# A six-stage decoder: weight loads issued from two queues, and 64-row matmul tiles for scores and residuals in the first self attention

**Profiler page.** How to read it: one execution, slowest core, us unless ns; L and a number is a source line. 1 busy time by engine, 2 the same in 40 slices (tenths; PEclk the granted TensorE clock), 3 DMA queues, 4 the chain that set the end, 5 groups by cost and what they waited for, 6 DMA issues and landing times. The chain is left out here.

```text
span 5615.1 us, 113002 instructions
## 1 busy us (share of the span) xinstructions
PE 4734.6 (84%) x38113; PEld 3573.6 (64%) x38113; DVE 2942.3 (52%) x12817; ACT 2929.2 (52%) x6767; POOL 1851.3 (33%) x2230
## 2 busy tenths in 40 slices
PE   5899999996896899996599999958888885888794
PEld 3677777775554677774477777746666652555563
DVE  3666666673563344442344444437777772455224
ACT  1867677673564333331255555527777771445333
POOL 1666666664111244444111222101222221111443
PEclk6999999997898899998699999979999996999897
DMA  1000000000112111111388888833333322000224
GB/s 28 1 9 9 9 9 7 7 5 8 42 35 53 32 34 35 34 35 31 93 194 194 192 191 196 191 84 97 96 93 95 99 67 86 24 29 30 61 62 136
DMA packets 648520, 383.53 MB, mean 68 GB/s; under 512 B 276195, under 2 KB 633995, under 8 KB 647696
## 3 DMA queue, kind: packets, MB, share of 16 engines
q1 hardware_dynamic: 639088, 359.47, 24.9%
q0 software_dynamic: 8864, 16.83, 1.0%
HBM read 236.79 MB, written 141.19 MB: 67 GB/s over the span
## 5 line engine op out<-in xcount | busy, mean ns | idle before, releaser
L2564 ACT ACTIVATE xa_E<-xa_E,xa_neg_max 128x256 f32<-128x256 f32 x1024 | 436.9, 501 | 21.4 <-DVE xa_neg_max L2637 21.0
L2633 DVE CUSTOM_DVE_ANT_0 xa_E<-xa_scores,xa_mask 128x256 f32<-128x256 f32 x1024 | 371.9, 420 | 66.2 <-PE xa_scores L2498 64.4
L663 ACT ACTIVATE sa_probs<-sa_scores,sa_minus_top 128x64 f32<-128x64 f32 x1536 | 386.1, 342 | 0.2
L2145 ACT ACTIVATE sa_E<-sa_E,sa_top 128x256 f32<-128x256 f32 x512 | 218.3, 497 | 273.6 <-DVE sa_top L2215 273.6
L2484 PE MATMUL xa_turned<-xa_ident,xa_E 128*128 128x128 f32 x2048 | 286.1, 278 | 37.7 <-ACT xa_E L2564 26.8
L461 POOL TENSOR_TENSOR sa_kept<-sa_probs,sa_chosen 128x512 f32<-128x512 f32 x192 | 244.0, 1271 | 216.3 <-ACT sa_probs L663 206.5
L1477 POOL TENSOR_TENSOR ff_act<-ff_act,ff_masks 128x512 f32<-128x512 f32 x128 | 162.2, 1267 | 455.3 <-DVE ff_act L1645 455.3
L1638 DVE TENSOR_TENSOR ff_gate_up_second<-ff_gate_up_first,ff_change 128x512 f32<-128x512 f32 x128 | 88.0, 688 | 412.9 <-PE ff_change L1534 347.2
L763 DVE MATCH_REPLACE8 sa_chosen<-sa_top,sa_scores 128x64 f32<-128x64 f32 x1536 | 300.9, 209 | 0.3 <-issue 0.2
L2484 PEld LDWEIGHTS xa_turned<-xa_ident,xa_E 128*128 128x128 f32 x2048 | 227.9, 141 | 101.0 <-ACT xa_E L2564 64.8
L1051 DVE TENSOR_REDUCE ff_q_padded<-ff_scores 128x2 f32<-128x512 f32 x256 | 165.2, 688 | 220.0 <-PE ff_scores L1032 219.0
(11 more groups left out here) (532 smaller groups left out, 13435.3 us busy)
## 6 DMA issues: line engine op xcount, KB each, us to landing
xa_mask<-in_mask_Bx16xSxS_ff_dram SPq DMA_DIRECT2D x256, 256.0 KB, 3.0
rpe_q_rows<-sa_rows_out SPq DMA_DIRECT2D x64, 512.0 KB, 3.7
rpe_k_rows<-sa_rows_out SPq DMA_DIRECT2D x64, 512.0 KB, 5.4
sa_sums<-rpe_sums SPq DMA_DIRECT2D x64, 512.0 KB, 4.8
sa_bq<-rpe_q_rows SPq DMA_DIRECT2D x192, 94.0 KB, 4.2
sa_bk<-rpe_k_rows SPq DMA_DIRECT2D x192, 94.0 KB, 4.2
rpe_sums<-sa_E SPq DMA_DIRECT2D x384, 47.0 KB, 2.1
ff_x<-act SPq DMA_DIRECT2D x48, 256.0 KB, 3.4
```

The source lines that it names most:

```text
L663: ins = nc.scalar.activation(e[:, n % 2, k * NK:(k + 1) * NK], sS[:, n % 3, k * NK:(k + 1) * NK], ACT.Exp, bias=nb[:, n % 2, k:k + 1], sca ...
L2145: ins = nc.scalar.activation(E[:, 4 * (m % 2) + a, t, :], E[:, 4 * (m % 2) + a, t, :], ACT.Exp, bias=top[:, m % 2, a, t:t + 1])
L2564: ins = nc.scalar.activation(e, e, ACT.Exp, bias=ntop[:, n % 4, i, t:t + 1], scale=1.0)
L2633: nc.vector.tensor_tensor_reduce(out=E[:, n % 6, t, :], in0=s_bank[n % 4][:, t * S:(t + 1) * S], in1=mask[:, g % 4, i, t, :], scale=1.0, s ...
```

**Old kernel.**

| what | before |
|---|---|
| median of 3 runs | 5614.97 us (5612.78 to 5617.26) |
| profiled execution, own time | 5616.89 us |
| its span | 5615.1 us |
| TensorE busy | 4734.6 us (84%) |
| TensorE weight load busy | 3573.6 us (64%) |
| VectorE busy | 2942.3 us (52%) |
| ScalarE busy | 2929.2 us (52%) |
| GpSimd busy | 1851.3 us (33%) |
| mean granted TensorE clock | 0.922 of full speed |

**Computes.**

```python
q = (x @ Wq.T + bq).reshape(-1, TOTAL, K_DIM)        # TOTAL = 48, K_DIM = 16
q = _ln(q, gq, bq_ln)
key = key / jnp.linalg.norm(key, axis=-1, keepdims=True)
scores = jnp.einsum('bnd,nkd->bnk', q, key)          # 64 keys for each head
_, topi = jax.lax.top_k(flat, TOP_K)                 # TOP_K = 8
sc = jax.nn.softmax(flat + -1000000.0 * mask, axis=-1).reshape(scores.shape)
out = jnp.einsum('bnk,nkd->bnd', sc, value)
out = out + q @ Wres.T + bres
out = out @ Wmem.T + bmem                            # 64 values for each head
...
```

**Change tried.**

`load_weights` splits the loads over two queues, even ones issued by SyncE and odd ones by ScalarE. The first `plain` loads of a stage are issued without waiting for zeroed tiles, and tiles in `late` are zeroed by VectorE. In the second self attention, loads that go to whole tiles come first. In the first self attention one score step now covers two ticks (both token halves) with 64-row matmuls: each of the two row halves holds 4 heads and writes 256 columns of its own PSUM bank. In `mixed` the value matmuls of 128 rows come first, then the residual matmuls, which use the 64 rows that hold the 32 that are not zero, upper and lower half in turn. The scores leave PSUM in one copy for two ticks, and the v heads in two copies for one.

```diff
             pool.wait_ge(done, 1)
 
 
-def load_weights(nc, sc, ident, zeroed, loads, turned):
-
-
-
-
-    s_zero, s_load = sc.sem("w_zeroed"), sc.sem("w_loaded")
+def load_weights(nc, sc, ident, zeroed, loads, turned, plain=0, late=()):
+
+
+    s_zero, s_late, s_load = sc.sem("w_zeroed"), sc.sem("w_late"), [sc.sem(f"w_loaded{i}") for i in range(2)]
     s_tr, s_ev = sc.sem("w_transposed"), [sc.sem(f"w_evacuated{i}") for i in range(2)]
     with ExitStack() as ctx:
         slots = [ctx.enter_context(nc.psum_tensor(f"{sc.prefix}_wt{i}", [P, 512], F32)) for i in range(8)]
         with nc.Block() as block:
+            def issue(eng, i):
+                for n in range(i, len(loads), 2):
+                    if zeroed and n >= plain and n - 2 < plain:
+                        eng.wait_ge(s_zero, len(zeroed))
+                    eng.dma_start(*loads[n]).then_inc(s_load[i], 16)
+
             @block.gpsimd
             def _(pool):
                 for t in zeroed:
                     nc.gpsimd.memset(t, 0.0).then_inc(s_zero, 1)
+                pool.wait_ge(s_zero, len(zeroed))
 
             @block.sync
             def _(sp):
-
-                if zeroed:
-                    sp.wait_ge(s_zero, len(zeroed))
-                for dst, src in loads:
-                    sp.dma_start(dst, src).then_inc(s_load, 16)
-                sp.wait_ge(s_load, 16 * len(loads))
+                issue(sp, 0)
+                for i in range(2):
+                    sp.wait_ge(s_load[i], 16 * len(range(i, len(loads), 2)))
 
             @block.tensor
             def _(pe):
                 if turned:
-
-                    pe.wait_ge(s_load, 16 * len(loads))
+                    for i in range(2):
+                        pe.wait_ge(s_load[i], 16 * len(range(i, len(loads), 2)))
                 for n, (src, dst) in enumerate(turned):
                     p, f = src.shape[0], int(np.prod(src.shape[1:]))
                     if n >= 8:
@@ -179,14 +181,18 @@
 
             @block.vector
             def _(dve):
+                for t in late:
+                    nc.vector.memset(t, 0.0).then_inc(s_late, 1)
                 for n in range(0, len(turned), 2):
                     src, dst = turned[n]
                     p, f = src.shape[0], int(np.prod(src.shape[1:]))
                     dve.wait_ge(s_tr, n + 1)
                     nc.vector.tensor_copy(dst, slots[n % 8][0:f, 0:p]).then_inc(s_ev[0], 1)
+                dve.wait_ge(s_late, len(late))
 
             @block.scalar
             def _(act):
+                issue(act, 1)
                 for n in range(1, len(turned), 2):
...
-        rep, e, em, sS = (sc.sb(n, [P, k, 8 * NK]) for n, k in (("chosen", 2), ("probs", 2), ("kept", 3), ("scores", 3)))
+        rep, e, em = (sc.sb(n, [P, k, 8 * NK]) for n, k in (("chosen", 2), ("probs", 2), ("kept", 3)))
+        sS = sc.sb("scores", [P, 2, NT, 8 * NK])
...
-        score = [sc.ps(f"score{i}") for i in range(2)]
+        score = sc.ps("score", (P, 2, 512))
...
-            def scores(n):
-                b, c, t = n // NS, n % NS // 2, n % 2
+            def scores(m):
+
+                b, c = m // QC, m % QC
                 pe.wait_ge(s_qT, 3 * b + c // 2 + 1)
-                if n >= 2:
-                    pe.wait_ge(s_sS, n - 1)
-                nc.tensor.matmul(score[n % 2][:, :], qT[:, b % 2, c, t * P:(t + 1) * P], kblk[:, c % 4, :], start=True, stop=True).then_inc(s_sc, 1)
+                if m >= 1:
+                    pe.wait_ge(s_sS, m)
+                for t in range(NT):
+                    for i in range(2):
+                        r = slice(64 * i, 64 * i + 64)
+                        ins = nc.tensor.matmul(score[:, i, S * t:S * t + S], qT[r, b % 2, c, t * P:(t + 1) * P], kblk[r, c % 4, S * i:S * i + S],
+                                               start=True, stop=True)
+                ins.then_inc(s_sc, 1)
...
-                for a in range(4):
+                cells = [(t, a) for t in range(NT) for a in (0, 2, 1, 3)] if c in (2, 3) else [(0, a) for a in (0, 2, 1, 3)]
+                for t, a in cells:
+                    tok = slice(t * P, (t + 1) * P)
                     if c in (2, 3):
-                        for t in range(NT):
-                            to, tok = slice(512 * t + a * P, 512 * t + (a + 1) * P), slice(t * P, (t + 1) * P)
-                            nc.tensor.matmul(o[:, to], wT[:, 4 * c + a, tok], vblk[:, 4 * c + a, :], start=True, stop=False)
-                            ins = nc.tensor.matmul(o[:, to], qT[:, b % 2, c, tok], wr[:, a, :], start=False, stop=True)
+                        to = slice(512 * (a // 2) + S * t + P * (a % 2), 512 * (a // 2) + S * t + P * (a % 2) + P)
+                        nc.tensor.matmul(o[:, to], wT[:, 4 * c + a, tok], vblk[:, 4 * c + a, :], start=(t == 0 and a % 2 == 0), stop=False)
                     else:
-                        to = slice(a * S, (a + 1) * S)
-                        nc.tensor.matmul(o[:, to], vblk[:, (4 * c + a) % 16, :], wT[:, 4 * c + a, :], start=True, stop=False)
-                        ins = nc.tensor.matmul(o[:, to], wr[:, a, :], qT[:, b % 2, c, :], start=False, stop=True)
+                        nc.tensor.matmul(o[:, a * S:(a + 1) * S], vblk[:, (4 * c + a) % 16, :], wT[:, 4 * c + a, :], start=(a % 2 == 0), stop=False)
+                for t, a in cells:
+                    r, tok = slice(64 * (a // 2), 64 * (a // 2) + 64), slice(t * P, (t + 1) * P)
+                    if c in (2, 3):
+                        to = slice(512 * (a // 2) + S * t + P * (a % 2), 512 * (a // 2) + S * t + P * (a % 2) + P)
+                        ins = nc.tensor.matmul(o[:, to], qT[r, b % 2, c, tok], wr[r, a, :], start=False, stop=(t == 1 and a % 2 == 1))
+                    else:
+                        ins = nc.tensor.matmul(o[:, a * S:(a + 1) * S], wr[r, a, :], qT[r, b % 2, c, :], start=False, stop=(a % 2 == 1))
                 ins.then_inc(s_C, 1)
...
-                    scores(T + 2)
+                    if T % 2 == 0:
+                        scores((T + 2) // 2)
...
-            def copy_scores(n):
-                act.wait_ge(s_sc, n + 1)
-                if n >= 3:
-                    act.wait_ge(s_rep, n - 2)
-                    act.wait_ge(s_e, n - 2)
-                nc.scalar.copy(sS[:, n % 3, :], score[n % 2][:, :]).then_inc(s_sS, 1)
+            def copy_scores(m):
+                act.wait_ge(s_sc, m + 1)
+                if m >= 2:
+                    act.wait_ge(s_rep, 2 * m - 2)
+                    act.wait_ge(s_e, 2 * m - 2)
+                nc.scalar.copy(sS[:, m % 2, :, :].rearrange("p t (i k) -> p i t k", i=2), score[:, :, :].rearrange("p i (t k) -> p i t k", t=NT)).then_inc(s_sS, 1)
...
-                        nc.scalar.copy(v[:, :, 8 * (i - 2):8 * (i - 2) + 8, 0:DH], o[:, :].rearrange("p (t h e) -> p t h e", t=NT, e=DH)).then_inc(s_v, 1)
+                        for k in range(2):
+                            ins = nc.scalar.copy(v[:, :, 8 * (i - 2) + 4 * k:8 * (i - 2) + 4 * k + 4, 0:DH],
+                                                 o[:, 512 * k:512 * k + 512].rearrange("p (t h e) -> p t h e", t=NT, e=DH))
+                        ins.then_inc(s_v, 1)
...
-                    copy_scores(T + 1)
+                    if T % 2 == 1:
+                        copy_scores((T + 1) // 2)
...
-                dve.wait_ge(s_sS, n + 1)
+                dve.wait_ge(s_sS, n // 2 + 1)
...
-                         [(wo_raw[:, oc, c * P:(c + 1) * P], woT[:, c, oc * P:(oc + 1) * P]) for oc in range(DC) for c in range(DC)])
+                         [(wo_raw[:, oc, c * P:(c + 1) * P], woT[:, c, oc * P:(oc + 1) * P]) for oc in range(DC) for c in range(DC)], 1)
...
-            load_weights(nc, sc, ident, [qw_r[:, :, :], kw_r[:, :, :], tq[:, :, :], tk[:, :, :], zero[:, :], rvx[:, :, :], extq[:, :, :, :],
-                                         extk[:, :, :, :], rve[:, :, :], vx[:, :, :, :, :, :], bq[:, :, :, :], bk[:, :, :, :]], loads, turned)
+            load_weights(nc, sc, ident, [qw_r[:, :, :], kw_r[:, :, :], tq[:, :, :], tk[:, :, :], rvx[:, :, :], rve[:, :, :], zero[:, :],
+                                         extq[:, :, :, :], extk[:, :, :, :], bk[:, :, :, :]], loads[16:27] + loads[0:16] + loads[27:], turned, 11,
+                         [vx[:, :, :, :, :, :], bq[:, :, :, :]])
...
-        load_weights(nc, sc, ident, [vp[:, :, :, :, :]], loads, [])
+        load_weights(nc, sc, ident, [vp[:, :, :, :, :]], loads, [], len(loads))
...
-        load_weights(nc, sc, ident, [qp[:, :, :, :, :], kp[:, :, :, :, :], vp[:, :, :, :, :]], loads, [])
+        load_weights(nc, sc, ident, [qp[:, :, :, :, :], kp[:, :, :, :, :], vp[:, :, :, :, :]], loads, [], len(loads))
```

(6 more changed lines are left out.)

**Predicted.** The prediction took TensorE to bound the first self attention, with loads on the path between stages. It summed 5615 - 115 (tiles) - 64 (loads) = 5436 us and predicted 5435 us, range 5385 to 5500 us.

**Effect.** The kernel now needs 1.1% less time.

| what | before | after |
|---|---|---|
| median, four runs each | 5616.11 us (5612.78 to 5619.55) | 5556.82 us (5534.33 to 5566.0) |
| ratio, 95% interval | | 0.9888 (0.9858 to 0.9919) |
| profiled execution, own time | 5616.89 us | 5534.33 us |
| its span | 5615.1 us | 5532.6 us |
| TensorE busy | 4734.6 us | 4616.1 us |

The account below looks back on a forecast made before the run.

Parts of the forecast that it names:

- TensorE is the bound: First self attention: TensorE, busy 472 of 500 us, sets the time, so columns taken from it shorten the stage.
- a third lost to waits for ScalarE: First self attention: a third of the at most 167 us gain goes to waits for ScalarE; 115 us stay.
- The work saved on TensorE: First self attention, 64-row halves side by side: scores save about 90 us, residuals 56 and 21; 167 us at most.
- doubled records without overlap: First self attention, way to a slower kernel: 64-row records don't overlap, costing 384 x 109 ns more columns; 5640 us, slower 0.03.
- the waits for the single score buffer: Same slower case: TensorE waits for ScalarE every second tick, about 0.5 us x 96; slower 0.03.
- The loads: Between stages, where TensorE waits for loads: earlier zeroing, reordered loads and two queues save 64 us, all on the path.
- The term of the first feed-forward part: Weight loads of the first feed-forward part: shorter issue and waits for zeroed tiles save 10 us, estimated by halves.
- The second self attention: Its loads: moved memsets, 11 loads ahead of the zeroing and the rest on two queues save about 27 us.
- The first self attention: Its loads: shorter issue and waits for zeroed tiles save 5 us, estimated by halves.
- The last stage: Its loads: shorter issue and waits for zeroed tiles save 12 us, estimated by halves.

**Why the prediction was wrong.**

**"TensorE is the bound" was the step that failed.** I forecast that columns taken from TensorE in the first self attention would shorten it, less a third lost to waits for ScalarE, because TensorE was busy 472 of 500 us there; the other engines' 64 to 72% I took for slack. For 29 of the 76.8 us of a sequence (one of 16, of 12 ticks each) that was false. GpSimd then has the scaling of q, a layer norm with gain, shift and residual add, and its part of every tick, 22.6 us without a break, and VectorE waits for the residual add and follows with 7 us of its own, at the end of which it makes hq, the queries of the linear attention, before TensorE may go on. From where GpSimd starts this run of work to the matmul that waits for its end, it is 29.29 us in both kernels. Before, TensorE's own work filled all but 4.65 us of that stretch, which made it look like the bound; after, it waited 9.5 us in it. The 4.39 us wait for hq at its end was in the trace of before, 53 us in 1,000, and it was the sign that another chain set the time; I did not follow it back.

**The main cause of the small gain is thus this chain of GpSimd and VectorE, set by GpSimd's order of work: it kept the stretch at 29.29 us, though TensorE had 4.8 us less to do in it.** That this chain, and not TensorE, held both kernels was shown by runs. With 240 of 256 columns of that norm left out, the kernel before fell from 5616 to 5496 us and the changed kernel from 5557 to 5418 us. With all work kept and the norm's tail only put five to six ticks later, the changed kernel took 5404 us (ratio to the kernel before 0.9636, interval 0.9617 to 0.9656). With ScalarE relieved of 15 of 16 columns of an exponential instead, it took 5544 us, and the sequence stayed at 75.1 us.

**It is the first limit and not the only one.** With the norm's columns left out in both kernels, a sequence took 68.6 us with the old tiles and 65.3 us with the new ones: the tiles gained 3.3 us, and 5.4 of the 8.7 us of saved work were still lost. The waits of TensorE in that changed kernel are for what ScalarE copies out of PSUM (the turned kept values wT, 24.2 us, and the queries qT, 12.8 us, between 200 and 1200 us) and for GpSimd's scaling of q (17.7 us). This second layer was read from the trace; no run takes it away.

**The work saved on TensorE was sized nearly right.** The forecast said 167 us; the steps in the trace give 8.7 us a sequence, 139 us. 64-row records in alternate halves do overlap: eight of 256 columns take 0.96 us, where two of 512 took 0.86 for half of the scores. So the way in which I thought the kernel could become slower, doubled records without overlap, did not happen, and the waits for the single score buffer came to 2.4 us in the whole stage. Of the 8.7 us only 1.7 reached the time. New waits take 5.3 us a sequence (70 us in 13 sequences), and a longer stretch at half clock about 1.2 us. With the tiles alone the kernel took 5591 us, ratio 0.9961 (0.9947 to 0.9975).

**I expected a third of the gain to be lost, to ScalarE.** A third of 167 us leaves 111 us and not the 115 us that I wrote, a slip that changes nothing. About four fifths of it was lost. In the kernel as it is ScalarE was the wrong engine; it comes next once GpSimd is relieved.

**The clock was left out of the sum.** After the wait of about 4 us TensorE runs at half clock, 1.2 GHz: the granted clock is 0.50 in the 5 us behind it. Sixteen 65-column records then take 3.67 us instead of 2.00. The tick behind the wait lasts 10.6 us in the changed kernel, and 6.2 us (725.85 to 732.09) with the same work in the run with the norm moved, where there is no wait. So the wait costs 4.0 us in itself and 4.4 us behind it, in each sequence. In the kernel before it cost about 3.2 us behind it (10.34 us, less 0.86 us for the score matmuls that this tick still had and 6.24 us). Moving the norm shortens the stretch by 6.7 us, from 29.29 to 22.62, and the tick behind it by 4.4 us: together 11.1 us, where a sequence gets 10.8 us shorter. The Trainium skill, page "TensorE: Matmul & The Clock Gate", section "What's actually happening", states that the engine is throttled by default and released by activity; the clock of 0.50 behind the wait, and of 1.00 from 746 to 750 us with TensorE at work in between, agrees.

**The loads were forecast at 64 us.** The traces show 42 us of shorter gaps, and with the new loads alone the kernel took 5589 us, ratio 0.9948 (0.9927 to 0.9968), about 29 us. The term of the first feed-forward part failed most, 0.1 us for 10: its transfers run at 190 GB/s with one queue and at 197 GB/s with two, so halving the issues moved next to nothing. The second self attention gave 20 us for 27: with two queues, one of them took 14.4 us to issue four small loads. The first self attention gave 1.4 us for 5. The last stage gave 12 us, as forecast.

**What stays open:** why the clock at the start of the last stage is 0.86 in one execution and 0.71 in another of the same code. It is the largest part seen of the changed kernel's spread (5534 to 5566 us), and it blurs the gain of the loads, which is 42 us in the gaps and 29 us in the time. How the lost gain divides between waits and half clock was read from the traces and not tried by itself. In the kernels as they are, VectorE stands idle 3.2 us for the residual add because its statistics come before hq in its order; the runs that relieve GpSimd and the one that moves the norm take this wait away too, so how much of the gain would come from VectorE's order alone is not shown. Nor was the norm moved in the kernel before, so what the 64-row tiles are worth beside that move is not known.

**What to carry to other kernels.**

An engine that is busy a third of the span, and less than TensorE in the very stage, can still hold it (here 320 against 472 of 500 us): take its work tick by tick and look for a stretch without a break. If a wait in the trace has the same length before and after work is taken from the engine that waits, follow its releaser back to the engine that never paused. Then try to move work in that engine's order before taking any away: here it was worth about 2.5% (ratio to the kernel before 0.9636 instead of 0.9888), more than twice the 1.1% that 64-row tiles and second load queues gave together. And expect the next limit close behind: with the first one relieved, the tiles still gave only 3.3 of the 8.7 us that they save.

**What the hardware showed that I had not expected.**

A wait of about 4 us on TensorE cost nearly as much again or more in half clock behind it (3.2 us behind 4.4 before, 4.4 us behind 4.0 after), while waits of 0.59 to 1.51 us, 3.1 us of them in one sequence, left the granted clock at 1.00 between 200 and 700 us in the run with the norm moved. The same code took 938.5 us of one stage in one execution and 955.7 us in another, most of it by the clock granted at the start (0.86 and 0.71 in the first 100 us of its loop). And a second queue did next to nothing for loads whose transfers already filled the time: 38.35 and 38.26 us from the start of the first feed-forward part to its loop.
